# Storing the last two steps of a recurrence from the channel layout, in transfers of 4-byte elements

**Profile.** The page is one execution under the profiler, slowest core; times in us unless marked ns, Lnnn a source line. Parts: engine busy times, 40 slices in busy tenths (PEclk is TensorE's granted clock), DMA queues, the critical chain, the costliest instruction groups (busy, mean ns, idle before and its releaser), DMA issues.

```text
span 731.3 us, 45991 instructions
## 1 busy us (share of the span) xinstructions
PE 671.5 (92%) x18840; PEld 629.5 (86%) x18840; DVE 292.0 (40%) x1579; ACT 501.1 (69%) x5151; POOL 6.2 (1%) x18
## 2 busy tenths in 40 slices
PE   6999999999999999999999999999999999999997
PEld 6888888888888888888888888888888888888886
DVE  6633344433343433444433344433443333344332
ACT  6766666666666666666666666666666666666665
POOL 3000000000000000000000000000000000000000
DMA  8000000000000000000000000000000000000000
GB/s 295 8 11 8 9 11 12 9 12 8 9 12 11 10 11 8 9 11 12 9 11 8 9 12 11 9 11 7 9 11 9 12 11 7 10 11 10 8 9 5
DMA packets 12262, 12.36 MB, mean 17 GB/s; under 512 B 1802, under 2 KB 11029, under 8 KB 12057
## 3 DMA queue, kind: packets, MB, share of 16 engines
q1 hardware_dynamic: 11979, 9.46, 4.3%
q0 software_dynamic: 64, 0.00, 0.0%
q10 hardware_dynamic: 14, 0.00, 0.0%
HBM read 7.36 MB, written 2.10 MB: 13 GB/s over the span
## 4 chain that ended last, share of the span: by engine, by line
PE 78%; ACT 14%; issue 5%; DMA 1%; SPq 1%; DVE 0%
PE acc L382 32%; PE acc L302 18%; ACT h_pre L587 14%; PE pre L382 9%; PE pre L302 6%; PE p_w L339 4%; PE pre L355 4%; PE p_w L327 2%; PE p_w L319 2%; DMA w_f<-w_dram 1%; PE pre L352 1%; SPq L232 0%; DVE w_s L862 0%; ACT w_s L647 0%; PE p_w L516 0%
## 5 line engine op out<-in xcount | busy, mean ns | idle before, releaser
L587 ACT ACTIVATE h_pre<-pre 128x2 f16<-128x2 f32 x2046 | 240.7, 170 | 220.5 <-PE pre L382 218.5
L382 PEld LDWEIGHTS acc<-h_pre,wh_s 128*128 128x128 f16 x7161 | 272.6, 105 | 76.8 <-issue 55.7
L382 PE MATMUL acc<-h_pre,wh_s 128*128 128x2 f16 x7161 | 335.5, 165 | 0.0
L762 DVE TENSOR_TENSOR h_lo<-p_f,h_pre 128x4 f16<-128x4 f32 x1024 | 165.8, 162 | 423.3 <-ACT p_f L593 418.4
L298 PEld LDWEIGHTS <-wh_s 128*128 128x128 f16 x3068 | 322.5, 105 | 13.2 <-DVE acc L757 0.4
L382 PE MATMUL pre<-h_rnd,wh_s 128*128 128x2 f16 x3066 | 225.7, 166 | 0.1
L382 PE MATMUL acc<-h_lo,wh_s 128*128 128x2 f16 x3069 | 223.5, 165 | 0.0
L302 PE MATMUL acc<-h_pre,wh_s 128*128 128x2 f16 x1023 | 168.1, 164 | 51.1
L597 ACT ACTIVATE h_f<-acc 128x4 f32<-128x4 f32 x1023 | 186.3, 182 | 0.4 <-PE acc L382 0.4
L595 ACT ACTIVATE h_rnd<-acc 128x4 f16<-128x4 f32 x1021 | 172.5, 169 | 0.0
L302 PE MATMUL acc<-h_lo,wh_s 128*128 128x2 f16 x1023 | 166.8, 163 | 0.0
(11 more groups left out here) (127 smaller groups left out, 238.1 us busy)
## 6 DMA issues: line engine op xcount, KB each, us to landing
w_f<-w_dram SPq DMA_DIRECT2D x8, 512.0 KB, 7.8
x_in<-x_dram SPq DMA_DIRECT2D x32, 64.0 KB, 2.3
out_dram<-o_row SPq DMA_DIRECT2D x63, 32.0 KB, 2.0
w_f<-w_dram SPq DMA_DIRECT2D x1, 256.0 KB, 4.4
base_f<-base_dram SPq DMA_DIRECT2D x1, 256.0 KB, 10.3
wh_f<-wh_dram SPq DMA_DIRECT2D x1, 256.0 KB, 10.5
wx_f<-wx_dram SPq DMA_DIRECT2D x1, 256.0 KB, 11.5
out_dram<-o_row SPq DMA_DIRECT2D x1, 30.0 KB, 2.2
```

Of the source, the lines that this page charges most:

```text
L382: return nc.tensor.matmul(dst, wh_s[:, pw, ki, mo * P:(mo + 1) * P], h[:, par, ki, :], start=False, stop=True, skip_group_check=True)
L587: nc.scalar.activation(h_pre[:, n % 2, m, :], src, func, scale=scale).then_inc(s_hpre[(n // HALF) % 2], 1)
L762: nc.vector.tensor_sub(h_lo[:, par].rearrange("p m b -> p (m b)"), p_f[:, 0:COLS], h_pre[:, par].rearrange("p m b -> p (m b)")).then_inc(s ...
```

**Old kernel.**

| what | before |
|---|---|
| median time, three executions | 733.49 us |
| profiled execution: its time, its span | 733.06 us, 731.3 us |
| PE busy | 671.5 us, 92% |
| ACT busy | 501.1 us, 69% |
| DVE busy | 292.0 us, 40% |
| DMA packets in the whole span | 12,262, 12.36 MB |
| chain that ended last | PE 78%, ACT 14%, issue 5%, DMA 1%, SPq 1% |
| granted TensorE clock, the last 11.8 us | 1.00 |

**Reference program.**

```python
xW = einsum('ntd,dh->nth', y, Wx) + b
def step(prev_h, xw):
    next_h = tanh(prev_h @ Wh + xw)
    return next_h, next_h
_, h_t = scan(step, h0, swapaxes(xW, 0, 1))
out = y + swapaxes(h_t, 0, 1)          # (2, 1024, 256), float32
```

**Patch.** The last half is split at 14 steps instead of 15. The first 14 are summed and turned inside the last half, when the step with index 14 has been issued, one step sooner. The last two steps aren't turned at all: VectorE writes their sum to o_last in the channel layout (128 partitions x 2 sequences x 4 values), and ScalarE's queue stores it in two transfers, one for each sequence. In each one 128 partitions give four elements of 4 bytes, and neighbouring channels lie in neighbouring partitions, so that no two elements of a partition are neighbours in the output. The transpose of 4 rows and the copy of its result are gone.

```diff
-        o_last = sb("o_last", [COLS, P])
+        o_last = sb("o_last", [P, NB, 2 * NM])
...
-        MOST = (HALF - 1) * COLS
+        MOST = (HALF - 2) * COLS
...
-            sync.dma_start(out_rows[T - HALF:T - 1], o_row[0:MOST, :]).then_inc(s_store, 16)
+            sync.dma_start(out_rows[T - HALF:T - 2], o_row[0:MOST, :]).then_inc(s_store, 16)
...
                 pe.wait_ge(s_osum, turned_out[0] + 1)
                 nc.tensor.transpose(p_w[0:MOST, 0:P], o_sum[:, 0:MOST], ident[:, :]).then_inc(s_oturn, 1)
-                pe.wait_ge(s_osum, turned_out[0] + 2)
-                nc.tensor.transpose(pre[A][0:COLS, 0, 0:P], o_sum[:, MOST:MOST + COLS], ident[:, :]).then_inc(s_oturn, 1)
...
                     chain_step(half, u, last=last and half == B and u == HALF - 1)
+                    if last and half == B and u == HALF - 2:
+                        turn_last()
...
-            turn_last()
...
             act.wait_ge(s_olast, 1)
-            act.dma_start(out_rows[T - 1:T], o_last[:, :]).then_inc(s_end, 16)
-            act.wait_ge(s_end, 16)
+            with nc.allow_non_contiguous_dma("the last two steps go out from the layout in which they are"):
+                for bb in range(NB):
+                    act.dma_start(out[bb, T - 2:T, :].rearrange("t (m p) -> p (t m)", p=P),
+                                  o_last[:, bb, :]).then_inc(s_end, 16)
+            act.wait_ge(s_end, NB * 16)
...
                     chain_step(half, u)
+                    if last and half == B and u == HALF - 2:
+                        dve.wait_ge(s_hkeep[B], HALF - 1)
+                        nc.vector.tensor_add(o_sum[:, 0:MOST], cols(y_cur[:, HALF:BLOCK - 2]),
+                                             h_f[:, HALF:BLOCK - 2, :].rearrange("p t c -> p (t c)")).then_inc(s_osum, 1)
...
-            dve.wait_ge(s_hkeep[B], HALF)
-            nc.vector.tensor_add(o_sum[:, 0:MOST], cols(y_cur[:, HALF:BLOCK - 1]),
-                                 h_f[:, HALF:BLOCK - 1, :].rearrange("p t c -> p (t c)")).then_inc(s_osum, 1)
-            dve.wait_ge(s_hkeep[A], 1)
-            nc.vector.tensor_add(o_sum[:, MOST:MOST + COLS], cols(y_cur[:, BLOCK - 1:BLOCK]),
-                                 h_f[:, BLOCK - 1, :]).then_inc(s_osum, 1)
             dve.wait_ge(s_oturn, 1)
             dve.wait_ge(s_ofree, 1)
             nc.vector.tensor_copy(o_row[0:MOST, :], p_w[0:MOST, 0:P]).then_inc(s_orow, 1)
-            dve.wait_ge(s_oturn, 2)
-            nc.vector.tensor_copy(o_last[:, :], pre[A][0:COLS, 0, 0:P]).then_inc(s_olast, 1)
+            dve.wait_ge(s_hkeep[A], 1)
+            nc.vector.tensor_add(o_last[:, :, :].rearrange("p b (t m) -> p t m b", t=2), y_cur[:, BLOCK - 2:BLOCK],
+                                 h_f[:, BLOCK - 2:BLOCK, :].rearrange("p t (m b) -> p t m b", b=NB)).then_inc(s_olast, 1)
```

**Predicted.** The prediction took the chain of steps, then the last sum, transpose, copy and store, to set the end. It summed -0.75 + 0.1 + 0.76 + 0.8 = +0.9 us to 734.4 us, range 732.9 to 736.8 us.

**After the run.** Change in run time: +0.99%.

The changed kernel takes 740.51 us (median of 5 executions, 740.17 to 741.28), the kernel before 733.83 us (5 executions, 732.53 to 734.17). The ratio is 1.0099, 95% interval 1.0087 to 1.0110: 6.7 us slower. The profiled execution after the change took 740.17 us, with a span of 738.4 us.

The account below looks back on a forecast made before the run.

Parts of the forecast that it names:

- The path ahead of the store: Between the last sum's end and the store's issue: removing the transpose and the copy saves about 0.75 us.
- The early turn of the first 14 steps: In TensorE's gap before the last step's product: the turn starts only some 0.15 us ahead, charged 0.1 us.
- The second issue in series: On ScalarE's queue, behind the first issue: adds 0.76 us if it costs what the first costs.
- The elements: Final store, 64 elements per engine at 10 to 25 ns, partly hidden: 0.4 to 1.3 us, taken as 0.8.
- Packets of 512 bytes took: Basis for the small-write estimate: 3.5% of 16 x 3.1 us over 75 packets, 23 ns each.
- The strongest way to the slower side: Final store: 4-byte writes at 40 ns, 64 in line 2.6 us, 736.2 us; slower by over 0.2% had chance 0.38.
- The earlier store of 56 rows stays off the path: Store of the earlier rows, near the end: it ends sooner and stays off the path; no size given.
- the forecast of +0.9 us: Whole change, acting on the last 4 us: -0.75 + 0.1 + 0.76 + 0.8 = +0.9 us, so 734.4 us.

**Why the prediction was wrong.**

The forecast was 734.4 us, at most 736.8 us; measured were 740.51 us. The main cause: in the changed kernel 16 writes of 4 bytes fall into each 64 bytes of HBM, and the marks that tell of their landing come late, long after the DMA engines' last packet. From the first issue of the two transfers to the last mark it is 10.2 us, 8.3 us of it after the last packet; the store of 4 rows before the change had its last recorded mark 0.3 us after its last packet. With the same 1,024 elements written 64 bytes apart into a scratch tensor in HBM, the transfers land 2.7 and 2.8 us behind their issues, and with them side by side in such a tensor 10.6 and 11.6 us.

- **The path ahead of the store, "about 0.75 us" removed with the transpose and the copy: right.** From the start of the last sum to the issue it is 0.21 us instead of 0.94 us, 0.73 us less.
- **The early turn of the first 14 steps, inside the last step but one, "I charge the chain 0.1 us": a shade too much.** The next product starts 0.76 us behind that of the step ahead of it, and not 0.69 us, but the last step makes this up. With the early turn kept and the last two steps turned together and stored as rows, the time was 733.88 us, a ratio of 1.0004 to before (0.9994 to 1.0013).
- **The second issue in series, 0.76 us: too large.** The two issues took 0.42 and 0.52 us and the second started 0.45 us behind the first.
- **The elements, "between 10 and 25 ns for each of 64 in a line", 0.4 to 1.3 us: the step that failed.** It counted the time in which a DMA engine is busy with a packet. That was even less than forecast, 7.5 ns. It took for granted that the landing follows the last packet as closely as with rows of 512 bytes, 0.3 us. The last mark came 8.3 us behind. The output rows in the profile before are whole runs of 512 bytes, so no row of that profile shows several small writes into one short piece of HBM. The number of elements wasn't the right quantity either: with one transfer, 512 elements instead of 1,024, it was again 10.2 us from the issue to the last mark.
- **"Packets of 512 bytes took" 23 ns each: misread.** The 75 packets of that queue are 60 rows, 27 ns each, and 15 marks of 4 bytes, 9 ns each; 23 ns is the mean of both. The marks already showed how short a small packet can be. This made the estimate no better or worse where it mattered.
- **The strongest way to the slower side, 40 ns for each of 64 elements, 736.2 us: right in direction, wrong in kind and too small.** It, too, was a cost for each element in its engine's line.
- **"The earlier store of 56 rows stays off the path": right, but narrowly.** It no longer ends early: its last recorded mark is 7.9 us behind its last packet, where it was 0.3 us, and comes at 737.22 us, 0.75 us ahead of the last mark of the small writes. With one of the two transfers left out, its last mark came after theirs (739.75 and 739.46 us).

The sum closes. From the start of the last sum to the end it was 3.2 us and is 10.8 us, +7.6 us: -0.7 us to the first issue, +0.4 us to the second, and +7.9 us from the last issue to the last mark (728.99 to 730.84 us before, 728.22 to 737.97 us now). The two spans differ by 7.1 us, as the last sum came 0.5 us sooner after the change, and the medians by 6.7 us, as the profiled execution before was 0.8 us below its median and the one after 0.3 us below its own.

With one write in each 64 bytes, 64 or 512 bytes apart, the end is 3.8 to 4.1 us behind the start of the last sum, 0.6 to 0.9 us more than before. The second issue started 0.63 us behind the first there, and the last issue landed 0.7 to 1.0 us later than the issue before the change. So the forecast of +0.9 us, made of 0.76 and 0.8 us for these two, fits a kernel that has no two writes in the same 64 bytes.

That such writes wait for each other is an inference: the landing grows later with their number (after the last packet 3.2 us with four in 64 bytes, 6.1 us with eight, 8.3 to 10.2 us with sixteen) and not with the number of all elements. The run with one write in 64 bytes differs from these in a second point, too: its packets did not run among those of the 56 rows.

The Trainium skill, on its page "DMA: Bandwidth & Descriptors", says under "Rules for kernel authors" that a last dim that isn't contiguous becomes one descriptor for each element; the trace agrees, with 1,024 element packets for 1,024 elements. The same page of the Trainium skill, under "Specifications", has DMA engines do a read-modify-write below 512 bytes. The measurements limit what follows from it: 4-byte writes 64 or 512 bytes apart landed in 2.4 to 2.8 us, so being small alone isn't what costs here, and 64 bytes apart there are eight in each 512 bytes, so sharing 512 bytes isn't either. That each write of a piece has to read what the one ahead of it wrote would explain a waiting that grows with 4, 8 and 16 writes; it is only argued, and no run shows the reading itself.

**What to carry to other kernels.**

Before storing from a layout in which the contiguous dimension of the output lies across partitions, count how many separate writes fall into each 64 bytes of HBM. With 4, 8 and 16 of them the store landed late here, by some 0.5 to 0.8 us for each write beyond the first, and another store under way landed late with it; a transpose and a copy of 0.75 us are then cheap. Even with one write in 64 bytes the many small elements gained nothing: the end came 0.6 to 0.9 us later than with the transpose. A DMA's cost isn't its packets' busy time: look at the landing marks, and where the chain of waits ends several us ahead of the span's end, look there first.

**What the runs showed of the hardware.**

- The profile's busy time of a 4-byte packet is 7.5 ns and says nothing of its arrival: no packet ran behind 730 us, and the marks came up to 738.0 us.
- The lateness doesn't go by the count of all elements: from the first issue to the last mark it was 10.2 us for 512 elements in one 2 KB stretch and 10.2 us for 1,024 in two.
- From the last packet to the last landing it took 0.7 to 0.9 us with one write in 64 bytes, 3.2 us with four, 6.1 us with eight and 8.3 to 10.2 us with sixteen. Whether the piece is of 32 or 64 bytes isn't settled, nor whether it matters which DMA engine makes the writes.
- A store of 56 rows of 512 bytes, on another queue and with packets of its own that ran among the small ones, had its last mark 3.0, 5.1 and 7.9 to 10.4 us behind its last packet with four, eight and sixteen small writes in 64 bytes, and 0.3 to 0.4 us where the small packets came after it. Whether its data or only its marks were late isn't shown.
